# Two layers of attention: full-array score matmuls with zeroed query halves, and a pair's first value tile one tile later

## What was changed

Every query block now has two buffers of 128 partitions: one with the first head's 64 rows and zeros below, one with zeros above and the second head's rows. GpSimd writes the zeros once per layer, before TensorE enters attention, and VectorE writes only its 64 rows of each buffer (two instructions instead of one). A score matmul takes all 128 rows of keys against one of these buffers. In a pair's second tile (kc = 1) the values of the first are no longer computed; both are computed in the third tile. `units` spreads the projection work differently. In layer 1 the bias of the values shares a buffer with the fourth exponential buffer, and for qi < 8 VectorE writes the next query block before it copies the turned output.

```diff
@@ -126,7 +126,7 @@
     c_qmm, c_qev, c_qrot, c_qr = sems("c_qmm", 2), sem("c_qev"), sem("c_qrot"), sems("c_qr", 2)
     c_s, c_exp, c_av = sems("c_s", 2), sems("c_exp", 2), sems("c_av", 2)
     c_o, c_ot, c_nrm = sems("c_o", 2), sems("c_ot", 2), sems("c_nrm", 2)
-    c_msk = sem("c_msk")
+    c_msk, c_qz = sem("c_msk"), sem("c_qz")
     c_gx, c_xz, c_pm, c_pa = sem("c_gx"), sem("c_xz"), sem("c_pm"), sem("c_pa")
     c_opj, c_fuse = sems("c_opj", 2), sems("c_fuse", 2)
@@ -224,7 +224,9 @@
                     self.wqb = [57344, 45056]
                     self.vt = [8192 + 264 * kc for kc in range(15)] + [46080]
                     self.qt, self.cs = 47104, 47744
-                    self.wv_sb, self.q = 51840, [53888, 54400, 54912]
+                    self.wv_sb = 51840
+                    self.qz = [[a16t[:, 32768 + 512 * (2 * i + h):33280 + 512 * (2 * i + h)] for h in range(2)]
+                               for i in range(3)]
                     self.pt = [2 * TC * i for i in range(4)]
                     self.oall = [12288, 12288 + NHC * TC]
                     self.wo_sb = 24576
@@ -234,11 +236,11 @@
                     o += self.nkv * T
                     self.vt = [o + 1056 * kc for kc in range(16)]
                     o += 16 * 1056
-                    self.q = [o, o + TC, o + 2 * TC]
-                    o += 3 * TC
-                    self.bvb = o
-                    o += 1024
+                    qs = [a16t[:, o + TC * i:o + TC * i + TC] for i in range(5)] + [rt[:, 64:320].bitcast(BF16)]
+                    self.qz = [qs[2 * i:2 * i + 2] for i in range(3)]
+                    o += 5 * TC
                     self.pt = [o + 2 * TC * i for i in range(4)]
+                    self.bvb = self.pt[3]
                     o += 8 * TC
                     self.wv_sb = o
                     self.oall = [o, o + NHC * TC]
@@ -269,18 +271,18 @@
 
                 n = self.nkc[qi // 8]
                 if n == 4:
-                    at = {1: (0, 1, 2), 2: (3, 4, 5), 3: (6, 7, 17)}
+                    at = {1: (0, 1, 2, 3), 2: (4, 5, 6, 7), 3: (17,)}
                 elif n == 8:
-                    at = {1: (0, 1, 2), 2: (3, 4), 3: (5, 17), 4: (6, 7), 5: (9, 10, 11), 6: (12, 13, 14), 7: (15, 16)}
+                    at = {1: (0, 1, 2), 2: (3,), 3: (4, 5), 4: (6, 7, 17), 5: (9,), 6: (10, 11, 12), 7: (13, 14, 15, 16)}
                 elif n == 12:
-                    at = {1: (0, 1, 2), 2: (3, 4), 3: (5,), 4: (17,), 5: (6, 7), 6: (9,), 7: (10, 11), 8: (12,),
-                          9: (13,), 10: (14, 15), 11: (16,)}
+                    at = {1: (0, 1, 2), 3: (3, 4), 4: (5, 17), 5: (6, 7), 6: (9,), 7: (10,), 8: (11,),
+                          9: (12, 13), 10: (14, 15), 11: (16,)}
                 elif self.L:
-                    at = {1: (0, 1, 2), 2: (3,), 3: (4,), 4: (17,), 5: (5,), 6: (6,), 7: (7,), 8: (9,), 9: (10,),
-                          10: (11,), 11: (12,), 12: (13,), 13: (14,), 14: (15,), 15: (16,)}
+                    at = {1: (0, 1), 3: (2,), 4: (3, 17), 5: (4,), 6: (5,), 7: (6,), 8: (7,), 9: (9,),
+                          10: (10,), 11: (11,), 12: (12,), 13: (13,), 14: (14, 15), 15: (16,)}
                 else:
-                    at = {1: (0, 1, 2), 2: (3,), 3: (4,), 4: (17,), 5: (5,), 6: (6,), 7: (7,), 8: (9,), 9: (8,),
-                          10: (10,), 11: (11,), 12: (12,), 13: (13,), 14: (14,), 15: (15, 16)}
+                    at = {1: (0, 1), 3: (2,), 4: (3, 17), 5: (4,), 6: (5,), 7: (6,), 8: (7,), 9: (9,), 10: (8,),
+                          11: (10, 11), 12: (12,), 13: (13,), 14: (14, 15), 15: (16,)}
                 return at.get(kc, ())
 
             def heads(self, p):
@@ -429,6 +431,7 @@
                 g.dma_start(out=a16t[:, a.cs:a.cs + 2 * T], in_=cs2[:, :]).then_inc(c_tab[L], 16)
             else:
                 ffn_done(g, L)
+                g_zero(g, a)
                 g.dma_start(out=a16t[:, a.bvb:a.bvb + 1024], in_=l1_bvbc[:, :]).then_inc(c_bv, 16)
                 g.dma_start(out=a32t[:, a.bob:a.bob + 1024], in_=l1_bobc[:, :]).then_inc(c_bo, 16)
             for c in range(2 * L, a.nkv):
@@ -449,9 +452,18 @@
             g.dma_start(out=a16t[:, a.wqb[p % 2]:a.wqb[p % 2] + 1024],
                         in_=a.wq[p]).then_inc(c_qw[L][p % 2], 16)
 
+        def g_zero(g, a):
+
+            for za, zb in a.qz:
+                g.memset(za[64:128, :], 0.0)
+                i = g.memset(zb[0:64, :], 0.0)
+            i.then_inc(c_qz, 1)
+
         def g_att(g, a):
             L = a.L
             ffn_done(g, L)
+            if L == 0:
+                g_zero(g, a)
             if L == 1:
                 g_wq(g, a, 0)
                 g_wq(g, a, 1)
@@ -943,12 +955,10 @@
                 t.wait_ge(c_qr[L], qi + 1)
             k0 = a.kfm + a.heads(qi % 8)[0] * T + kc * 128
             f = a.first(qi, kc)
-            q0 = a.q[qi % 3]
             ps = pst[i % 2]
-            t.matmul(ps[:, f:512], a16t[0:64, k0:k0 + 128], a16t[0:64, q0 + f:q0 + TC],
-                     start=True, stop=True)
-            m = t.matmul(ps[:, 512 + f:1024], a16t[64:128, k0:k0 + 128], a16t[64:128, q0 + f:q0 + TC],
-                         start=True, stop=True)
+            for h in range(2):
+                m = t.matmul(ps[:, 512 * h + f:512 * h + 512], a16t[:, k0:k0 + 128], a.qz[qi % 3][h][:, f:TC],
+                             start=True, stop=True)
             m.then_inc(c_s[L], 1)
 
         def t_oturn(t, a, qi):
@@ -995,6 +1005,7 @@
             L = a.L
             ffn_done(t, L)
             t.wait_ge(c_ms[L], 1)
+            t.wait_ge(c_qz, L + 1)
             if L == 1:
                 t_kv(t, a)
             if L == 0:
@@ -1017,7 +1028,9 @@
                     t_scores(t, a, i + 2)
                 for u in a.units(qi, kc):
                     t_unit(t, a, qi, u)
-                if i:
+                if kc == 2 and qi:
+                    t_av(t, a, i - 2)
+                if i and (kc != 1 or qi == 0):
                     t_av(t, a, i - 1)
             t_av(t, a, ntile - 1)
             if L == 0:
@@ -1437,14 +1450,16 @@
                     if sc == 0:
                         v_late(v, ic)
 
-        def v_rope(v, a, ps, t0, o, signal):
+        def v_rope(v, a, ps, t0, outs, signal):
 
             v.tensor_tensor(a32t[:, a.rt:a.rt + TC], ps, a16t[:, a.cs + T + t0:a.cs + T + t0 + TC], ALU.mult)
             v.tensor_tensor(a32t[:, a.rt + TC:a.rt + 2 * TC], a16t[:, a.qt:a.qt + TC],
                             a16t[:, a.cs + t0:a.cs + t0 + TC], ALU.mult)
             v.drain()
-            v.tensor_tensor(a16t[:, o:o + TC], a32t[:, a.rt:a.rt + TC],
-                            a32t[:, a.rt + TC:a.rt + 2 * TC], ALU.add).then_inc(signal, 1)
+            for p, n, out in outs:
+                i = v.tensor_tensor(out[p:p + n, :], a32t[p:p + n, a.rt:a.rt + TC],
+                                    a32t[p:p + n, a.rt + TC:a.rt + 2 * TC], ALU.add)
+            i.then_inc(signal, 1)
             v.drain()
 
         def v_kv(v, a):
@@ -1467,7 +1482,7 @@
                             v.wait_ge(c_krot, n)
                         v.tensor_copy(a16t[:, a.qt:a.qt + TC], pb[n % 4]).then_inc(c_kev[0], 1)
                         v.wait_ge(c_krot, n + 1)
-                        v_rope(v, a, pb[4 + n % 2], tc * TC, o, c_krope)
+                        v_rope(v, a, pb[4 + n % 2], tc * TC, [(0, 128, a16t[:, o:o + TC])], c_krope)
                     else:
                         v.tensor_scalar(a16t[:, o:o + TC], pb[n % 4], cst32[:, C_BQK + 8 + c:C_BQK + 9 + c],
                                         None, ALU.add).then_inc(c_kev[1], 1)
@@ -1490,7 +1505,7 @@
 
             L = a.L
             qc, p = qi // 8, qi % 8
-            q0 = a.q[qi % 3]
+            za, zb = a.qz[qi % 3]
             v.wait_ge(c_qmm[L], qi + 1)
             if qi >= 3:
                 v.wait_ge(c_s[L], a.base[qi - 2])
@@ -1501,9 +1516,10 @@
                 if qi >= 13 and qi % 2:
                     v_apply1(v, (qi - 13) // 2)
                 v.wait_ge(c_qrot, qi + 1)
-                v_rope(v, a, pb6[:, :], qc * TC, q0, c_qr[0])
+                v_rope(v, a, pb6[:, :], qc * TC, [(0, 64, za), (64, 64, zb)], c_qr[0])
             else:
-                v.tensor_scalar(a16t[:, q0:q0 + TC], pb6[:, :], cst32[:, C_BQK + p:C_BQK + p + 1],
+                v.tensor_scalar(za[0:64, :], pb6[0:64, :], cst32[0:64, C_BQK + p:C_BQK + p + 1], None, ALU.add)
+                v.tensor_scalar(zb[64:128, :], pb6[64:128, :], cst32[64:128, C_BQK + p:C_BQK + p + 1],
                                 None, ALU.add).then_inc(c_qr[1], 1)
 
         def v_oev(v, a, qi):
@@ -1589,9 +1605,11 @@
                     v_oev(v, a, qi - 1)
                 if qi >= 9:
                     v_fuse(v, a, qi - 9)
+                if L and qi < 8 and qi + 2 < 32:
+                    v_q(v, a, qi + 2)
                 if qi:
                     v_nrm(v, a, qi - 1)
-                if qi + 2 < 32:
```

(1 more changed line is left out.)

## The computation

```python
# layer 0: 16 query heads, 4 key/value heads of 64, rotary embedding, no mask
Q, K = rope(xn @ Wq), rope(xn @ Wk); V = xn @ Wv
s = softmax(Q @ K.T / 8) @ V @ Wo          # softmax over 2048 keys
g = silu(moe(xn))                           # 16 experts of 512, top 4, and a shared one
# layer 1: 16 heads of 64, causal
Q, K, V = split(xn @ W_qkv + b_qkv)
s = softmax(Q @ K.T / 8 + causal_mask) @ V @ W_out + b_out
g = silu((silu(xn @ Wg.T) * (xn @ Wu.T)) @ Wd.T)   # hidden 3072
```

## Baseline

| | us |
|---|---|
| median of 3 runs | 2310.03 (2305.67 to 2311.47) |
| profiled execution, its own time | 2308.09 |
| its span, slowest of 8 cores | 2306.5 |
| TensorE busy | 2154.1 (93%) |
| TensorE weight loads busy | 1091.4 (47%) |
| ScalarE busy | 1090.2 (47%) |
| VectorE busy | 793.2 (34%) |
| GpSimd busy | 519.6 (23%) |
| cores, shortest and longest span | 2279.1, 2306.5 |

### Its profile

One profiled execution on the slowest core, in us unless ns is written; L12 is line 12 of the kernel. 1 busy time (PEld: TensorE's weight loads), 2 busy tenths in 40 slices (PEclk: granted clock), 3 DMA queues, 4 the chain that ended last, 5 costly groups with the idle time before them and its releaser, 6 DMA issues.

```text
span 2306.5 us, 46139 instructions; the slowest of 8 cores (2279.1 to 2306.5 us)
## 1 busy us (share of the span) xinstructions
PE 2154.1 (93%) x16454; PEld 1091.4 (47%) x16454; DVE 793.2 (34%) x1469; ACT 1090.2 (47%) x1411; POOL 519.6 (23%) x700
## 2 busy tenths in 40 slices
PE   6988999999959889999999999999999999899997
PEld 3434445555525345555555544444444444445554
DVE  6673333333342122244444343200110043343334
ACT  4423333333301179999999811111111100678995
POOL 4344444555423500000000011100110000321111
PEclk9999999999989999999999999999999999999999
DMA  8026777546643520111112123400220120122211
GB/s 283 19 82 230 231 217 240 187 116 201 191 155 92 146 79 20 33 39 57 52 57 70 40 99 131 144 10 28 88 77 19 42 78 32 46 84 79 93 52 56
DMA packets 80936, 230.34 MB, mean 100 GB/s; under 512 B 27152, under 2 KB 27184, under 8 KB 75728
## 3 DMA queue, kind: packets, MB, share of 16 engines
q0 software_dynamic: 51056, 152.08, 21.3%
q1 hardware_dynamic: 29664, 75.31, 9.5%
HBM read 377.75 MB, written 41.68 MB: 182 GB/s over the span
## 4 chain that ended last, share of the span: by engine, by line
PE 76%; ACT 8%; DVE 6%; issue 4%; DMA 4%; DVEq 1%; POOL 1%; another core or an unknown queue 0%; ACTq 0%; SPq 0%; POOLq 0%
PE pst L948 8%; ACT a16t L1151 7%; PE pst L823 7%; PE pst L827 7%; PE pav L989 7%; PE pst L702 5%; PE pb L737 5%; PE pst L712 5%; PE pb L897 4%; PE pb L917 4%; PE pav L845 4%; PE pb L845 4%; PE pb L883 3%; PE pst L867 3%; DMA a16t<-l_wgu,idx 2%
## 5 line engine op out<-in xcount | busy, mean ns | idle before, releaser
L1151 ACT ACTIVATE a16t<-pst 128x1024 bf16<-128x1024 f32 (+1 forms) x832 | 745.4, 1001 | 74.6 <-PE pst L950 68.3
L989 PEld LDWEIGHTS pav<-a16t 128*128 128x128 bf16 x6272 | 288.4, 98 | 139.2 <-issue 64.4
L989 PE MATMUL pav<-a16t 128*128 128x65 bf16 x6272 | 332.0, 194 | 8.3 <-DVE a32t L1519 7.7
L948 PE MATMUL pst<-a16t 64*128 64x512 bf16 (+1 forms) x832 | 307.7, 370 | 30.0 <-ACT a16t L1151 26.7
L950 PE MATMUL pst<-a16t 64*128 64x512 bf16 (+1 forms) x832 | 312.1, 375 | 0.0
L1130 ACT ACTIVATE a32t<-pst 128x512 f32<-128x512 f32 x96 | 57.3, 597 | 287.8 <-PE pst L823 287.7
L823 PE MATMUL pst<-xn_sb,a16t 128*128 128x512 bf16 x768 | 181.4, 379 | 2.6 <-DMA a16t<-l_u 2.6
L1435 DVE TENSOR_TENSOR a16t<-a32t,pst 128x512 bf16<-128x512 f32 x96 | 66.1, 688 | 337.5 <-PE pst L827 336.5
L827 PE MATMUL pst<-xn_sb,a16t 128*128 128x512 bf16 x768 | 181.4, 379 | 0.0
L897 PE MATMUL pb<-xn_sb,a16t 128*128 128x512 bf16 x512 | 165.5, 388 | 10.5 <-DVE a16t L1506 5.7
L449 POOL DMA_DIRECT2D a16t<-l_wq x64 | 35.2, 550 | 485.6 <-PE pb L897 418.6
(11 more groups left out here) (194 smaller groups left out, 2918.9 us busy)
## 6 DMA issues: line engine op xcount, KB each, us to landing
y_d<-g_sb SPq DMA_DIRECT2D x79, 256.0 KB
a16t<-l_wq POOLq DMA_DIRECT2D x64, 256.0 KB, 3.0
a16t<-l_g POOLq DMA_DIRECT2D x48, 256.0 KB, 3.1
a16t<-l_u POOLq DMA_DIRECT2D x48, 256.0 KB, 3.3
a32t<-x_in SPq DMA_DIRECT2D x22, 512.0 KB, 4.5
x_res<-a32t SPq DMA_DIRECT2D x16, 512.0 KB, 2.9
a16t<-l_d SPq DMA_DIRECT2D x24, 256.0 KB, 3.0
a32t<-x_res SPq DMA_DIRECT2D x12, 512.0 KB, 4.7
```

The lines of the kernel that those rows point to most:

```text
L948: t.matmul(ps[:, f:512], a16t[0:64, k0:k0 + 128], a16t[0:64, q0 + f:q0 + TC], start=True, stop=True)
L989: m = t.matmul(pav[:, o0:o0 + 65], a16t[:, p0:p0 + 128], a16t[:, v0:v0 + 65], start=(kc == 0 and b % 2 == 0 and h == 0), stop=(kc == n - 1 ...
L1151: s.activation(a16t[:, pt:pt + 2 * TC].rearrange("p (h w) -> p h w", w=TC)[:, :, f:TC], pst[i % 2][:, 0:1024].rearrange("p (h w) -> p h w" ...
```

## Expected

ScalarE's exponentials, 0.90 us per tile, and TensorE were taken as nearly equal limits. Plus 10 us for scores, minus 8, minus 15, plus 7 for zeroing made 6 us faster: 2304 us, range 2280 to 2335.

## Timing with the edit

The edit cost 1.9% of the run time.

The changed kernel is slower: 2357.36 us median (2345.10 to 2419.55) against 2308.53 us, ratio 1.0192, 95% interval 1.0155 to 1.0228. The forecast was 2304 us with a range of 2280 to 2335. The profiled execution took 2349.16 us, its slowest core, core 3 as before, 2347.6 us. (In the experiments some cores reached the first attention up to 56 us later than before, core 7 at 848.3 us instead of 792.8, with nothing changed ahead of it. So the experiments are read by the stretches of attention on core 3 and not by their totals alone.)

What follows compares the result with a forecast made beforehand.

Steps and rivals of the forecast that it cites:

- TensorE's own account: Attention tiles: two scores and eight value matmuls on TensorE go from 0.66 to 0.68 us, mode changes vanishing.
- The step that failed: Score matmuls in both attentions: full-array scores add 0.02 us of TensorE time per tile, put down as plus 10 us.
- the tiles in which ScalarE is the limit: Attention tiles bound by the exponential: the scores' extra 0.02 us of TensorE time was to cost less there.
- The opposing case: Tiles with several projections: scores ending 0.2 us later starve ScalarE, 0.05 us per tile, 2345 us; chance of slower 0.31.
- The gain of the new order: Start of each pair of heads: later value tile and thinner projection load save 8 and 15 us.
- the vanished wait: First value tile of a pair: its wait for VectorE's normalisation, 7.7 us in all, goes; entered as minus 8.
- fuller work at a pair's start: Start of each pair: thinner projection load keeps ScalarE fed, 15 us back over 64 pairs.
- The zeroing: Ahead of each attention: six GpSimd writes of 0.4 to 0.8 us each, 5 to 10 us in all, entered as plus 7.
- VectorE's second write: VectorE's query-block writes, split in two: claimed to stay off the path, with no cost entered.

## Looking back

### Why the prediction was wrong

Two words are used below. A pair is two heads, which go through 16 tiles of 128 keys in layer 0, and a quiet tile is one with a single projection matmul or none.

**What was right.** TensorE's own account held. Two 64-row score matmuls side by side cost 0.32 us before the next work could start, and eight value matmuls 0.34 us before the scores; on the whole array they cost 0.43 and 0.25 us. So 0.66 us became 0.68 us, as forecast. The Trainium skill, page TensorEngine Tiling (Array Packing), section Tiling Modes, Key Properties, says that a change of the tiling mode drains TensorE. The trace agrees with it ahead of the scores, where 0.09 us less pass without such a change; behind them another 0.10 us is an estimate, if the two side by side stream as long as one 512-column matmul (0.215 us of the 0.32).

**The step that failed: the scores were priced as TensorE's work, at 10 us, and their later end at nothing.** They were worth 0.02 us per tile by that, and less where ScalarE is the limit. Measured with the 64-row scores alone put back, full-array scores cost 32.7 us: layer 0's exponentials go from 516.4 to 490.8 us from first to last, layer 1's from 328.0 to 320.9. This is the main cause of the slowdown. The cost lies in a loop through the buffers. There are two score buffers. Exponential i must end before scores i + 2 start, and these must end before exponential i + 2. With a 1.02 us exponential, 0.15 us to the scores, 0.59 us of scores and 0.16 us back, that loop takes 1.92 us for two tiles. With scores of 0.39 us it takes an estimated 1.70, below the 1.81 us of two exponentials 0.904 us apart, and so it was hidden. It was this latency that the change raised by 0.2 us, and it is in no engine's own work per tile. So the tiles in which ScalarE is the limit, which the forecast had down as safe, are the ones that lost.

That it is the loop and not TensorE's load was shown from both sides. With six of eight projection matmuls cut to 64 columns, TensorE has time to spare in quiet tiles. Two of these still take 1.91 us with full-array scores, and 1.81 us with 64-row ones, and the layer takes 503.1 against 479.8 us. And with one projection matmul moved between the two full-array scores, the same work but scores that end 0.215 us later, layer 0 grows by 25.0 us more and two such tiles take 2.13 us. A kernel with a third score buffer, which by this account would hide the loop (an estimated 1.91 / 3 = 0.64 us per tile against 0.904), was not run.

The Trainium skill, page Perfetto Trace Analysis, section Optimization Strategy under Identifying Performance Opportunities, has the general form: a gap that repeats on the engine that should be saturated can mean too few buffers for the next tile. The trace agrees in substance, with 0.07 us in every second quiet tile. But these gaps are not in the list of idle times, since a 1.02 us exponential overlaps its successor by 0.12 us when both are ready; they showed as 26.3 us more busy time.

**The opposing case had the size and not the place.** It said that scores ending 0.2 us later starve ScalarE in tiles with several projections, 0.05 us per tile, 2345 us. The time was 2345 to 2366 us and the loss in quiet tiles is (1.91 - 1.81) / 2 = 0.05 us each, but it falls mostly on these, and not on tiles with several projections: by the distances between exponentials, at least 0.6 of the 0.8 us that a pair lost. That its total comes near is luck in part: 0.05 us on all 832 tiles is 42 us, where the scores cost 32.7 us, and the rest of the way was made by an order that gained less than was put down and by the starts of the attentions.

**The gain of the new order was taken too high.** The forecast had 8 us for the vanished wait and 15 for fuller work at a pair's start. The wait did vanish (8.3 us to 0.0), but with 64-row scores the new order gives 4.9 us in layer 0 and 1.9 in layer 1, 6.8 in all; with full-array scores nothing in layer 0 (517.1 to 516.4) and 8.7 us in layer 1 (5 to 9 on other cores). The forecast took the half microsecond per pair that TensorE lost, some 32 us over 64 pairs, and put 23 of it down as gain. But most of layer 0's first eight pairs took 15.10 us and take 14.93 with the new order and 64-row scores, later ones 15.37 and 15.18 to 15.32, where 16 exponentials at the quiet distance would need 14.5.

**The zeroing was about right in size, and only in part for the reason given.** The forecast was 5 to 10 us for twelve writes of 0.4 to 0.8 us. Each write takes 0.52 us, and leaving them out shortens the two starts by 4.7 and 4.4 us. Of these 9.1 us some 5.3 are TensorE's wait, and some 4 are matmuls that ran at a lower granted clock behind it, which the forecast did not have. VectorE's second write, said to stay off the path, is on it ahead of the first scores, by 0.7 us in layer 0 and 0.8 us in layer 1 (TensorE waits 1.77 us there ahead of the second block, 1.01 before).

**The sum.** On core 3, +20.7 and +5.2 us in the two attentions (32.7 for the scores, less 6.8 for the order), +7.6 and +4.4 ahead of them, of which the zeroing is 9.1 and VectorE's second write 1.5, +3.5 before the change acts, for which no cause was sought, and -0.3 in the tail: 41.1 us.

### What to carry to other kernels

Beside the work of each engine per tile, add up the loop that one buffer goes through: producer's length from start to end, hand-over, consumer's length, hand-over. Divide it by the number of buffers and compare it with the busiest engine's distance per tile. Work on TensorE that costs the same throughput but ends later (two matmuls in turn for two side by side) is free only while that quotient stays below. When an engine's busy time rises and its instructions are listed shorter, look at the distances between their starts.

### What the runs showed that was not expected

Splitting a pair of scores around one other matmul, with not one instruction more, cost 36.7 us in the two attentions of core 3. And a few microseconds of waiting ahead of an attention cost nearly as much again in clock: behind the 4.9 us wait for the zeroing, eight matmuls ran in 3.57 us instead of 1.89 at a granted clock of 0.50. That does not take the zeroing: without it a 3.00 us wait for VectorE was followed by the same 3.57 us, and in the kernel before one of 2.31 us was on core 0, but not on core 3.
